# A gated attention and LoRA block: batch 1's quantised rows transposed by DMA, halved first tile and corrections, early constant products, new instruction orders

## The edit

Batch 1's quantised rows (tiles 4 to 7) are put in free slots of another buffer and transposed from SBUF to SBUF by a DMA issued on the SyncE queue, in place of eight TensorE transposes and a VectorE copy each. Tile 0 is loaded, quantised, centred and transposed in halves of 512 columns, and the corrections of every tile are added in halves; for tiles 3 to 7 they come ahead of the attention output. Twelve matmuls on constants run on TensorE once the first half of x has landed. The scalars are loaded by ScalarE's queue. The last output half is finished and stored in quarters. The order of calls is new on every engine. The diff, cut:

```diff
+        XQ_BY_DMA = (4, 5, 6, 7)
+        CORR_FIRST = (3, 4, 5, 6, 7)
...
+        def xq_rows(t):
+            j = t % TB
+            return raw[:, 2 + j // 2, :].bitcast(F16)[:, (j % 2) * D:(j % 2 + 1) * D]
...
+        def wait_xq_t(eng, t):
+            if t in XQ_BY_DMA:
+                eng.wait_ge(xq_t_in[t], 16)
+            else:
+                eng.wait_ge(xq_t_ready, 2 * (t + 1 - sum(i < t for i in XQ_BY_DMA)))
...
+            def load_x_half(h):
+                sl = slice(h * 512, (h + 1) * 512)
+                sp.dma_start(x_sb[:, 0, sl], x[0, 0:P, sl]).then_inc(x_in[0] if h else x0_half, 16)
...
+            def transpose_rows(t):
+                sp.wait_ge(xq_rows_ready, 2 * (t + 1))
+                sp.wait_ge(att_done[t - TB], NH)
+                sp.dma_start_transpose(xq_t[:, t % TB, :, :], xq_rows(t)).then_inc(xq_t_in[t], 16)
...
+            def store_last(q):
+                sp.wait_ge(final_done, NH * (T - 1) + q)
+                sl = slice(q * 256, (q + 1) * 256)
+                sp.dma_start(out[B - 1, (TB - 1) * P:TB * P, sl], x_sb[:, (T - 1) % XS, sl]).then_inc(out_done, 16)
...
-            sp.dma_start(par[:, :], scalars.broadcast_to([P, 6])).then_inc(par_in, 16)
-            load_x(0)
-            load_x(1)
+            load_x_half(0)
+            load_x_half(1)
             load_ctx(0)
             load_ctx(1)
+            load_x(1)
             load_ctx(2)
-            load_router()
             load_ctx(3)
             load_x(2)
-            load_ctx(5)
             load_ctx(4)
             load_x(3)
+            load_ctx(5)
             load_ctx(6)
             load_ctx(7)
-            load_piece(11)
-            load_piece(9)
+            load_x(4)
             load_piece(0)
-            load_x(5)
             load_piece(1)
             load_piece(2)
             load_piece(4)
+            load_piece(3)
+            load_piece(6)
+            load_ctx(10)
+            load_piece(11)
             load_piece(10)
-            load_piece(3)
-            load_x(4)
-            load_ctx(9)
             load_piece(5)
-            load_piece(6)
+            load_piece(8)
             load_piece(7)
             load_bias()
+            load_x(5)
+            load_piece(9)
             load_ctx(8)
-            load_ctx(10)
-            load_piece(8)
+            load_ctx(9)
             load_ctx(13)
+            load_ctx(12)
             load_ctx(11)
-            load_ctx(12)
-            load_x(6)
-            load_ctx(15)
+            load_router()
             load_ctx(14)
             store(0, 0)
+            load_ctx(15)
             store(0, 1)
+            transpose_rows(4)
+            load_x(6)
             store(1, 0)
+            transpose_rows(5)
+            store(1, 1)
             load_x(7)
-            store(1, 1)
             store(2, 0)
+            transpose_rows(6)
+            transpose_rows(7)
             store(2, 1)
...
+            def centre_x(t, h=None):
+                cols, parts = part(h)
+                act.wait_ge(xq_u8_ready, 2 * t + parts + (h or 0))
+                if t >= TB:
+                    act.wait_ge(ctx_u8_ready, 2 * K - 1 + (t % TB) // 2)
+                total = half_sum[:, h:h + 1] if parts == 1 else row_sum[:, t:t + 1]
+                nc.scalar.activation(xq_rows(t)[:, cols], xq_u8[:, cols], ACT.Identity, bias=mid_neg[:, :],
+                                     accum_out=total).then_inc(xq_rows_ready, parts)
...
+            act.dma_start(par[:, :], scalars.broadcast_to([P, 6])).then_inc(par_in, 16)
...
             quantise_ctx(0)
             quantise_ctx(1)
-            centre_x(0)
+            centre_x(0, 0)
+            centre_x(0, 1)
             quantise_ctx(2)
             quantise_ctx(3)
             centre_x(1)
...
-            def correct_x(t):
+            def correct_x(t, n):
                 dve.wait_ge(row_corr_ready, t + 1)
-                dve.wait_ge(corr_ready, NH * (t // TB + 1))
-                if t < TB:
-                    dve.wait_ge(x1_done, NH * (t + 1))
-                nc.vector.scalar_tensor_tensor(out=x_sb[:, t % XS, :], in0=x_sb[:, t % XS, :],
-                                               scalar=row_corr[:, t:t + 1], in1=corr[:, :], op0=ALU.add,
+                dve.wait_ge(corr_ready, NH * (t // TB) + n + 1)
+                if t not in CORR_FIRST:
+                    dve.wait_ge(x1_done, NH * t + n + 1)
+                elif t < TB:
+                    dve.wait_ge(xq_u8_ready, 2 * (t + 1))
+                sl = slice(n * 512, (n + 1) * 512)
+                nc.vector.scalar_tensor_tensor(out=x_sb[:, t % XS, sl], in0=x_sb[:, t % XS, sl],
+                                               scalar=row_corr[:, t:t + 1], in1=corr[:, sl], op0=ALU.add,
                                                op1=ALU.add).then_inc(x_corrected, 1)
...
+            def final_last(q):
+                dve.wait_ge(p2_done, NH * T)
+                sl = x_sb[:, (T - 1) % XS, q * 256:(q + 1) * 256]
+                nc.vector.scalar_tensor_tensor(out=sl, in0=base_acc(T - 1)[1][:, (q - 2) * 256:(q - 1) * 256],
+                                               scalar=th[:, 1:2], in1=sl, op0=ALU.mult,
+                                               op1=ALU.add).then_inc(final_done, 1)
...
-            ln1_stats(0)
-            ln1_stats(1)
+            ln1_stats(0, 0)
+            ln1_stats(0, 1)
+            gains()
             ln1_coef(0)
-            quantise_x(0)
+            quantise_x(0, 0)
             centre_ctx(0)
+            quantise_x(0, 1)
+            ln1_stats(1, 0)
+            ln1_stats(1, 1)
+            row_constant(0)
+            transposed_xq(0, 0)
             ln1_coef(1)
+            centre_ctx(2)
             quantise_x(1)
-            transposed_xq(0)
-            centre_ctx(2)
-            row_constant(0)
-            ln1_stats(2)
+            ln1_stats(2, 0)
+            transposed_xq(0, 1)
+            ln1_stats(2, 1)
+            ln1_stats(3, 0)
+            centre_ctx(4)
             transposed_xq(1)
-            centre_ctx(4)
             ln1_coef(2)
+            ln1_stats(3, 1)
             quantise_x(2)
-            ln1_stats(3)
             centre_ctx(6)
...
             router_scores(0)
             softmax(0)
+            ln1_stats(5, 0)
             route_copy(0)
             routed_t(0)
             final(0, 0)
-            quantise_x(5)
+            ln1_coef(4)
+            ln1_stats(5, 1)
             final(0, 1)
-            transposed_xq(4)
-            ln1_coef(6)
+            ln1_coef(5)
+            final(1, 0)
+            final(1, 1)
+            sum_ctx(9)
+            quantise_x(4)
             row_constant(4)
-            final(1, 0)
-            sum_ctx(9)
-            quantise_x(6)
             sum_ctx(10)
             sum_ctx(11)
-            final(1, 1)
+            quantise_x(5)
             sum_ctx(12)
+            ln1_stats(6, 0)
             sum_ctx(13)
+            row_constant(5)
             sum_ctx(14)
+            final(2, 0)
+            ln1_stats(6, 1)
             sum_ctx(15)
-            final(2, 0)
+            ln1_coef(6)
+            ln1_stats(7, 0)
+            ln1_stats(7, 1)
+            quantise_x(6)
             final(2, 1)
-            transposed_xq(5)
-            row_constant(5)
-            correct_x(4)
-            correct_x(5)
-            ln1_stats(7)
-            transposed_xq(6)
+            ln1_coef(7)
+            final(3, 0)
+            quantise_x(7)
+            correct_x(4, 0)
+            correct_x(4, 1)
...
+            def warm_up(count):
+                pe.wait_ge(x0_half, 16)
+                for _ in range(count):
+                    nc.tensor.matmul(acc[1][1][:, :].rearrange("p (j r) -> p j r", r=P), ones16[:, :],
+                                     ones16[:, :].unsqueeze(1).to_broadcast([P, 4, P]), start=True, stop=True)
...
+            warm_up(12)
+            transpose_xq(0, 0)
+            transpose_xq(0, 1)
             column_sum_step(0)
-            transpose_xq(0)
-            column_sum_step(1)
             attend_step(0, 0)
             attend_step(0, 1)
+            column_sum_step(1)
+            column_sum_step(2)
             attend_step(0, 2)
+            attend_step(0, 3)
+            column_sum_step(3)
             transpose_xq(1)
-            column_sum_step(2)
-            column_sum_step(3)
+            attend_step(0, 4)
+            column_sum_step(4)
             attend_step(1, 0)
             attend_step(1, 1)
             attend_step(1, 2)
-            attend_step(0, 3)
-            attend_step(0, 4)
-            column_sum_step(4)
             attend_step(1, 3)
+            column_sum_step(5)
+            attend_step(0, 5)
             attend_step(1, 4)
-            attend_step(0, 5)
             attend_step(0, 6)
+            column_sum_step(6)
+            attend_step(0, 7)
+            column_sum_step(7)
             attend_step(1, 5)
-            attend_step(0, 7)
             transpose_xq(2)
```

(154 more changed lines are left out.)

377 lines of the change are left out of this document (177 added, 200 removed).

## What the kernel has to compute

```python
x = x + tanh(g_xattn) * (fq(layernorm(x)) @ fq(ctx))     # x (2,512,1024), ctx (2,1024,1024)
h = layernorm(x)
x = x + tanh(g_ffn) * (h @ W.T + b + lora(h))            # W (1024,1024)

def fq(x):                      # 8-bit fake quantisation, given scale s and zero point z
    return (clip(round(x / s + z), 0, 255) - z) * s
def lora(h):                    # 8 experts of rank 16, one softmax routing for each batch
    q = h[:, 179:-1, :].mean(axis=1)
    r = softmax(q @ router_W.T + router_b)
    return einsum("bser,eor,be->bso", einsum("bsd,erd->bser", h, A), B, r) * 2
```

## Baseline

| | before |
|---|---|
| median of 3 runs | 178.53 us (177.26 to 179.01) |
| the profiled execution, its own time | 178.2 us |
| its span in the profile | 176.2 us |
| TensorE matmuls (PE) busy | 158.1 us, 90% |
| VectorE (DVE) busy | 112.4 us, 64% |
| ScalarE (ACT) busy | 66.7 us, 38% |
| GpSimd (POOL) busy | 61.6 us, 35% |
| share of the chain that ended last on PE | 60% |
| DMA queue of SyncE, share of 16 engines | 35.1% |

### Its profile

How to read it: one execution, slowest core, us unless ns; L and a number is a source line. 1 busy time by engine, 2 the same in 40 slices (tenths; PEclk the granted TensorE clock), 3 DMA queues, 4 the chain that set the end, 5 groups by cost and what they waited for, 6 DMA issues and landing times.

```text
span 176.2 us, 2234 instructions
## 1 busy us (share of the span) xinstructions
PE 158.1 (90%) x790; PEld 114.9 (65%) x790; DVE 112.4 (64%) x209; ACT 66.7 (38%) x87; POOL 61.6 (35%) x51
## 2 busy tenths in 40 slices
PE   0049899879999996999999999999999999999992
PEld 0023354457888875888775855488887788888881
DVE  0868999598699796895088987994953234100311
ACT  3097985777997859932110202022020000000000
POOL 2143457699599499500001024110790000000000
PEclk9999999999999999999999999999999999999999
DMA  3999999994085050171030100000000003200031
GB/s 68 412 366 411 375 392 389 390 405 139 0 276 206 26 212 0 68 233 60 0 119 2 60 29 34 0 0 4 0 0 0 0 0 141 100 0 0 18 149 71
DMA packets 10619, 22.71 MB, mean 129 GB/s; under 512 B 2034, under 2 KB 3058, under 8 KB 10610
## 3 DMA queue, kind: packets, MB, share of 16 engines
q1 hardware_dynamic: 10610, 22.58, 35.1%
HBM read 18.39 MB, written 4.19 MB: 128 GB/s over the span
## 4 chain that ended last, share of the span: by engine, by line
PE 60%; DVE 1%; issue 0%; DVEq 0%; ACT 0%
PE acc L993 15%; PE acc L995 14%; PE acc L994 14%; PE acc L957 8%; PE tr L988 2%; PE t_ps L993 1%; PE tr L924 1%; PE acc L1021 1%; PE t_ps L994 1%; PE t_ps L995 1%; DVE route_row L720 1%; DVE x_sb L742 0%; PE misc L1062 0%; PE misc L1056 0%; PE misc L975 0%; PE t_ps L975 0%
## 5 line engine op out<-in xcount | busy, mean ns | idle before, releaser
L993 PE MATMUL acc<-w_hi,xt_hi 128*128 128x512 f32 x96 | 38.0, 396 | 0.0
L995 PE MATMUL acc<-w_hi,xt_lo 128*128 128x512 f32 x96 | 37.4, 390 | 0.0
L994 PE MATMUL acc<-w_lo,xt_hi 128*128 128x512 f32 x96 | 37.4, 389 | 0.0
L742 DVE SCALAR_TENSOR_TENSOR x_sb<-acc,th,x_sb 128x512 f32<-128x512 f32 x16 | 11.7, 748 | 31.7 <-PE acc L995 31.7
L364 POOL TENSOR_TENSOR rstd<-var_eps,neg_half 128x1 f32<-128x1 f32 x16 | 9.7, 611 | 56.7 <-DVE var_eps L591 32.5
L374 POOL TENSOR_TENSOR w_lo<-w_land,w_hi 128x1024 fp32r<-128x1024 f32 x8 | 22.4, 2816 | 2.9 <-ACT w_hi L461 2.9
L586 DVE BATCH_NORM_STATS2 stats<-x_sb 128x6 f32<-128x512 f32 x32 | 20.5, 681 | 2.0 <-DMA x_sb<-x 2.0
L382 POOL TENSOR_TENSOR x_sb<-x_sb,gbias 128x1024 f32<-128x1024 f32 x8 | 19.9, 2498 | 5.4 <-DVE xhat L682 2.8
L995 PEld LDWEIGHTS acc<-w_hi,xt_lo 128*128 128x128 f32 x96 | 18.0, 188 | 3.8
L993 PEld LDWEIGHTS acc<-w_hi,xt_hi 128*128 128x128 f32 x96 | 18.0, 188 | 3.7
L994 PEld LDWEIGHTS acc<-w_lo,xt_hi 128*128 128x128 f32 x96 | 18.1, 188 | 3.6
(11 more groups left out here) (96 smaller groups left out, 245.7 us busy)
## 6 DMA issues: line engine op xcount, KB each, us to landing
x_sb<-x SPq DMA_DIRECT2D x8, 512.0 KB, 6.7
w_land<-ctx SPq DMA_DIRECT2D x8, 512.0 KB, 7.9
w_land<-w_t SPq DMA_DIRECT2D x8, 512.0 KB, 10.9
raw<-ctx SPq DMA_DIRECT2D x8, 512.0 KB, 5.3
out<-x_sb SPq DMA_DIRECT2D x16, 256.0 KB, 2.1
b_land<-b_t SPq DMA_DIRECT2D x2, 256.0 KB, 10.2
a_land<-a_t SPq DMA_DIRECT2D x2, 256.0 KB, 12.0
gbias<-bias SPq DMA_DIRECT2D x1, 512.0 KB, 13.9
```

The source lines that it names most:

```text
L742: nc.vector.scalar_tensor_tensor(out=sl, in0=base_acc(t)[n][:, :], scalar=th[:, 1:2], in1=sl, op0=ALU.mult, op1=ALU.add).then_inc(final_do ...
L993: nc.tensor.matmul(dst, lhs_hi, rhs_hi, start=first, stop=False)
L994: nc.tensor.matmul(dst, lhs_hi, rhs_lo, start=False, stop=False)
L995: return nc.tensor.matmul(dst, lhs_lo, rhs_hi, start=False, stop=last)
```

## Timing with the edit

New time over old: 0.966, so faster.

The changed kernel took 172.04 us (median of 4 runs, 171.47 to 172.33), the kernel before 178.04 us in the same comparison (median of 4, 177.26 to 179.01). The ratio is 0.966, 95% interval 0.960 to 0.972: 6.0 us faster. The profiled execution took 171.47 us with a span of 169.4 us, 6.8 us less than the span of before. The prediction was 175.3 us, 172.6 to 178.2.

What follows compares the result with a forecast made beforehand. TensorE was taken to bound the kernel from about 11 us to the last matmul. Savings of 1.8, 0.6, 1.7 and 0.3 us (gross 4.4) less 1.2 gave net 3.2: 178.5 - 3.2 = 175.3 us, range 172.6 to 178.2.

Steps and rivals of the forecast that it cites:

- the constant products: Front of the kernel: constant matmuls run while rows load, so TensorE is already at its fast rate; saves 1.8 us.
- the transposes by DMA: Middle: batch 1's four sets of transposes leave TensorE, 0.42 us each; saves 1.7 us.
- the tail: End of the kernel: the last VectorE step of 0.75 us and its store are halved; saves 0.3 us.
- The halves and the load order: Front: tile 0's halves and later loads of x1 and the gains bring first real work forward, about 0.6 us.
- VectorE's layer norm chain: Between 20 and 40 us: the chain feeds TensorE, which running ahead will wait more; gives back 1.2 us.
- The route column's wait: TensorE's wait for the route column: claimed to stay, with no gain counted.
- The rival of slow transposes: Batch 1: DMA transposes of some 8 us stall TensorE about 7 us, ending near 181 us; slower by over 1%: 0.07.

## Looking back

### Why the prediction was wrong

The main cause of the 6.0 us is the new order of calls and loads in batch 0's part, not the constant products: some 4 us. Of these, 1.35 us are shown by a run that moved one call, and about 2.5 us, in the first 60 us, are what is left when the transposes by DMA (2.1 us by a run without them) and the constants (nothing) are taken off. In the two profiled executions, 6.8 us apart of which up to 1 us is their own, 3.5 us are gained before LoRA's first product, 1.45 us at the route column, 1.8 us by the transposes that left TensorE, and nothing in the tail. The prediction had 3.2 us in all and put them together otherwise. It also started from 178.5 us, where the kernel before took 178.04 in the comparison. So its range of 172.6 to 178.2 us missed the 172.04 us by 0.6 us.

**The constant products were to save 1.8 us: wrong, they save nothing.** Their mechanism works. The first attention products take 0.39 us each before and 0.26 us each after, and TensorE's start-to-start is the 0.42 us of the slow rate without them. But these products are not what the end waits for. Without the constants the changed kernel took 172.26 us against 172.04, within the spread of the runs, and the kernel before with nothing but the constants took 177.74 us against 177.75. In both forms of the changed kernel TensorE starts the same attention step at 17.04 and 17.07 us, since VectorE centres the context tile for it at 16.26 and 16.30 us, behind statistics that wait for their load. In the kernel before, with and without the constants, it is the centring of a context tile too, with the step at 21.60 and 21.59 us. The slow rate is the one that the page "TensorE: Matmul & The Clock Gate" of the Trainium skill gives for a cold array, 426.7 ns for 512 columns, and 215.7 ns for a warm one (section "Wait — 56ns, not 53.3ns?"); the traces agree, with 0.42 us and, from 13.67 us on without the constants, 0.22 us. What it costs a kernel is another question, and here it cost nothing.

**The halves and the load order were to bring the first work forward by 0.6 us: the start did come forward, by 0.97 us** (9.99 us against 10.96; against the 10.5 us of five other traces in which nothing ahead of it differs from the kernel before, 0.5 us). A late start was not made up again in one execution of the changed kernel with its transposes back on TensorE: the first context tile was taken up 0.64 us later, and the router of batch 0 came 0.69 us later. No run tried the halves and the early loads alone, so their share of what the first 60 us gained stays open.

**VectorE's layer norm chain was to take 1.2 us back: wrong in sign.** This was the step that cost most: with it the first 60 us were to give 1.2 us (1.8 + 0.6 - 1.2), and they gave 2.5 to 3.5. It was read rightly that the chain feeds TensorE, but it was priced as if its length were fixed, though the diff reorders it. Before, VectorE needs 37.0 us from tile 0's first attention output to the query sum; after, 33.0 us. The first layer norm statistics of tiles 4 and 5, 1.7 us each, lie within that stretch before, with a wait of 1.70 us for tile 4's load; after, only a half of tile 4 is taken, ahead of it, and the rest comes behind the query sum. With tile 5's statistics and the second half of tile 4's put back ahead of tile 0's correction, and tile 5 loaded early for them, the stretch took 40.0 us and the kernel 178.94 us: the whole gain is lost. That is more than the 2.8 us of the calls, because the early load held ScalarE (1.4 us), a correction was drawn out beside a GpSimd product (2.64 us against 0.75), and TensorE ran 1.3 us slower behind a wait of 4.29 us.

The idle time of TensorE that the prediction gave to this chain, 0.49 and 0.93 us between 20 and 40 us, had other causes too. The first was a wait for a context tile's centring at 21.95 us. The second, like 0.77 us at 33.55 us, was ahead of a normalised half of tile 0, and what stood directly ahead of both halves was ScalarE's wait for a piece of W, 2.12 and 1.28 us. In the kernel before, with the pieces loaded earlier and tile 5's statistics later, these waits were gone and TensorE was 2.7 us ahead at 38 us, but by 50 us it had given this back to VectorE, whose stretch was as long as ever. By these traces the lead needs the loads, and keeping it needs the shorter stretch.

The same work moved about within the stretch gains nothing. In the kernel before, with tile 5's statistics later but still inside and the loads of W brought forward, the stretch stayed at 36.8 us and the time at 177.66 us. With the statistics of tiles 4 and 5 both behind tile 2's second layer norm it was 180.5 us, with or without the earlier loads of W. So the gain of the first 60 us belongs to a set of orders that has this work leave the stretch. How it divides between VectorE's, TensorE's and the loads' order was not separated: no run changed TensorE's order alone.

**The route column's wait was to stay: wrong, its 1.45 us went.** The prediction put this gain at nothing without a reason. The trace of before shows the logits done at 63.2 us and the scores taken at 65.52 us; VectorE was held 2.35 us in a call on one column and then took tile 6's statistics. With these statistics alone moved behind the routing, the kernel before took 176.40 us against 177.75.

**The transposes by DMA were to save 1.7 us: right.** The four sets, eight transposes each, take 1.8 us out of TensorE's timeline, and with them back on TensorE the changed kernel took 174.18 us, 2.1 us more. The rival of slow transposes did not come: 3.1 us from issue to landing each, 1.24 us of SyncE's queue, and no wait of TensorE. The page "Advanced Engine Details and Errata" of the Trainium skill says in its section on the X-bar transpose that such DMAs are as fast as regular ones on this chip. The trace bears this out only roughly: stores of the same 256 KB, which go to HBM and not to SBUF, take 2.3 us from issue to landing and 0.33 us of the queue.

**The tail was to save 0.3 us by halving the last output step: wrong, it saves nothing.** The end comes 3.7 us behind the start of the last product in both. Two VectorE steps of half the size take 0.88 us together where one took 0.75, and the last store's landing ends the span as before.

### What to carry to other kernels

A slow clock, a late start or a wait is worth its length only if what comes next is not waiting for something else: look for the first step at which both orders meet again, here the centring of a context tile at 17 us. In a kernel with in-order queues, list for each wait of the full engine what else stands ahead in the queue of the engine that it waits for, loads that are late included; work for a later batch that can leave the stretch altogether is worth moving, and work that is only shifted inside it is not.

### What the runs showed of the hardware

A small VectorE call can last as long as a large GpSimd one. In the kernel before, a call on 128x1 values took 2.35 us and ended at 63.91 us, with GpSimd's addition of 128x1024 values, which ended at 63.90 us; the same call takes 0.2 us elsewhere. Tile 1's correction took 3.47 us instead of 1.28 when it began together with a GpSimd product of 2.41 us, about its own time more than that product. Both VectorE calls read two operands from SBUF. The page "GPSIMD Engine Reference" of the Trainium skill says in its specifications that GpSimd's SBUF interfaces are shared with VectorE, with contention for VectorE instructions that have two SBUF inputs; these two cases agree, and no run took the GpSimd work away to prove it.

The granted clock reads 1.00 in the windows of the first 15 us, though products of 512 columns start 0.42 us apart there when no constants run. It is the spacing that shows the rate. With the statistics of tiles 4 and 5 put back ahead of tile 0's correction in the changed kernel, TensorE was idle for 4.29 us, and the granted clock of the windows around and behind that wait was 0.89 and 0.94: part of the 1.2 and part of the 2.4 GHz level, and 1.3 us on the next 6.9 us of work. Behind a wait of 2.10 us in the kernel before, with statistics and loads moved, the window read 0.83 and eight products took 3.60 us instead of 2.08.
